# The last eight tiles of layer 0: half of the gamma and beta work on VectorE, the next normalise ahead of the square, and a second bank for the output projection

### What does this kernel compute?

```python
# layer 0
q, k, v = query @ Wq + bq, key_in @ Wk + bk, key_in @ Wv + bv      # 16 heads of 32
scores = clip((0.5 * mask + 0.5) * (q @ k.T / sqrt(32)), -50, 50)
context = softmax(scores) @ v
resid = query + context @ Wo + bo
x = (resid - mean(resid)) * rsqrt(var(resid) + 1e-5) * gamma + beta
# layer 1: a Mamba-2 block, then a cross-attention; it begins with
x * rsqrt(mean(x * x) + 1e-5) * norm_w @ in_proj_w                  # ...
```

### What does the change do?

In the last eight tiles (56 to 63), the tiles 57, 59, 61 and 63 have gamma and beta applied by VectorE (with semaphores of their own) instead of GpSimd. For these eight tiles ScalarE's order in a step is normalise, then square of the tile before, instead of square, then normalise. The output projections of tiles 59, 61 and 63 go into the bank QUERY, which the queries used until slot 63, and a projection waits for the residual sum of the last tile that used the same bank.

```diff
+        DRAIN = SLOTS - 8
+        def by_vector(i):
+            return i > DRAIN and (i - DRAIN) % 2 == 1
+        def shifted_at(i):
+            if by_vector(i):
+                return late_shifted, (i - DRAIN) // 2
+            return shifted, sum(not by_vector(j) for j in range(i))
+        def out_bank(i):
+            return QUERY if i > SLOTS - PROJECT and i % 2 else OUT
...
             def project(i):
                 b, q = divmod(i, TQ)
-                w.wait_ge(summed, i - 1)
+                w.wait_ge(summed, i - 1 if out_bank(i - 1) == out_bank(i) else i - 2)
+                if out_bank(i) == QUERY:
+                    w.wait_ge(q_ready, SLOTS - 1)
...
-                    done = mm3(e, ps[:, OUT, :], ...
+                    done = mm3(e, ps[:, out_bank(i), :], ...
...
             def square(i):
                 b, q = divmod(i, TQ)
                 w.wait_ge(rms_ready, b - 1)
-                w.wait_ge(shifted, i)
+                w.wait_ge(*shifted_at(i))
...
-                if 0 <= t - SQUARE < SLOTS:
+                if 0 <= t - SQUARE < DRAIN:
                     square(t - SQUARE)
...
                 if 0 <= t - NORM < SLOTS:
                     normalise(t - NORM)
+                if DRAIN <= t - SQUARE < SLOTS:
+                    square(t - SQUARE)
...
                 if 0 <= t - PROJECT < SLOTS:
                     add_rest(t - PROJECT)
+                if 0 <= t - NORM < SLOTS and by_vector(t - NORM):
+                    i = t - NORM
+                    w.wait_ge(normed, i)
+                    w.wait_ge(gamma_loaded)
+                    w.wait_ge(beta_loaded)
+                    e.tensor_tensor(y[:, i % YR, :], y[:, i % YR, :], gamma[:], ALU.mult).then_inc(late_scaled.sem, 1)
+                    w.wait_ge(late_scaled, (i - DRAIN) // 2)
+                    e.tensor_tensor(y[:, i % YR, :], y[:, i % YR, :], beta[:], ALU.add).then_inc(late_shifted.sem, 1)
...
-                if 0 <= t - NORM < SLOTS:
+                if 0 <= t - NORM < SLOTS and not by_vector(t - NORM):
                     i = t - NORM
                     w.wait_ge(normed, i)
```

More of the change, by code:

```diff
@@ L347, in layer0 @@
         normed, scaled, shifted, squared = (s.one(n) for n in ("normed", "scaled", "shifted", "squared"))
+        late_scaled, late_shifted = s.one("late_scaled"), s.one("late_shifted")
         rms_ready, rinv_log, rinv_guess, rinv_step, rinv_stored = s.one("rms_ready"), s.one("rinv_log"), s.one("rinv_guess"), s.one("rinv_step", 4), s.dma("rinv_stored")
@@ L396, in project @@
                     w.wait_ge(c_low, b * KT + k)
-                    done = mm3(e, ps[:, OUT, :], [c_[:, b % 2, k, q * P:(q + 1) * P] for c_ in cs], [w_[:, k, :] for w_ in wo], k == 0, k == KT - 1)
+                    done = mm3(e, ps[:, out_bank(i), :], [c_[:, b % 2, k, q * P:(q + 1) * P] for c_ in cs], [w_[:, k, :] for w_ in wo], k == 0, k == KT - 1)
                 done.then_inc(projected.sem, 1)
@@ L510, in add_rest @@
                 w.wait_ge(normed, i - RR)
-                e.tensor_tensor(res[:, i % RR, :], ps[:, OUT, :], xb[:, i % XR, :], ALU.add).then_inc(summed.sem, 1)
+                e.tensor_tensor(res[:, i % RR, :], ps[:, out_bank(i), :], xb[:, i % XR, :], ALU.add).then_inc(summed.sem, 1)
                 w.wait_ge(summed, i)
@@ L599, in gpsimd_program @@
                     e.tensor_tensor(y[:, i % YR, :], y[:, i % YR, :], gamma[:], ALU.mult).then_inc(scaled.sem, 1)
-                    w.wait_ge(scaled, i)
+                    w.wait_ge(scaled, shifted_at(i)[1])
                     e.tensor_tensor(y[:, i % YR, :], y[:, i % YR, :], beta[:], ALU.add).then_inc(shifted.sem, 1)
```

### Where does the old version spend its time?

The page is one execution under the profiler, slowest core; times in us unless marked ns, Lnnn a source line. Parts: engine busy times, 40 slices in busy tenths (PEclk is TensorE's granted clock), DMA queues, the critical chain, the costliest instruction groups (busy, mean ns, idle before and its releaser), DMA issues. The chain is left out here.

```text
span 3209.7 us, 48865 instructions
## 1 busy us (share of the span) xinstructions
PE 3000.6 (93%) x17936; PEld 2244.6 (70%) x17936; DVE 2233.5 (70%) x3541; ACT 1509.9 (47%) x3252; POOL 1740.2 (54%) x1605
## 2 busy tenths in 40 slices
PE   8789999993999999999999999999999779999998
PEld 7545555552777777777777777877777666777775
DVE  3278989973877777677767777777777666666643
ACT  2256777764333333333333333333333266666663
POOL 0148899983756765576657656756676511111110
PEclk9989999996999999999999999999999889999999
DMA  5322333331322232223222222322232454444523
GB/s 190 108 68 91 103 110 106 105 128 59 115 81 74 89 113 73 83 89 103 66 100 90 92 70 84 109 86 69 89 115 72 136 154 152 140 140 140 154 81 102
DMA packets 198941, 331.48 MB, mean 103 GB/s; under 512 B 50592, under 2 KB 87072, under 8 KB 198192
## 3 DMA queue, kind: packets, MB, share of 16 engines
q1 hardware_dynamic: 198272, 327.58, 32.1%
q10 hardware_dynamic: 432, 0.79, 0.1%
HBM read 249.98 MB, written 78.32 MB: 102 GB/s over the span
## 5 line engine op out<-in xcount | busy, mean ns | idle before, releaser
L94 PE MATMUL mb_ps<-mb_yh,mb_wih 128*128 128x512 f32 (+1 forms) x1216 | 501.9, 413 | 38.1 <-DVE mb_cv L1108 33.8
L95 PE MATMUL mb_ps<-mb_yl,mb_wih 128*128 128x512 f32 (+1 forms) x1216 | 488.2, 402 | 0.0
L96 PE MATMUL mb_ps<-mb_yh,mb_wil 128*128 128x512 f32 (+1 forms) x1216 | 486.6, 400 | 0.0
L1108 DVE SCALAR_TENSOR_TENSOR mb_cv<-mb_ps,shared,mb_cv 128x511 f32<-128x511 f32 (+2 forms) x480 | 355.9, 741 | 83.8 <-ACT mb_cv L983 70.9
L1264 POOL TENSOR_TENSOR mb_xw<-mb_xp,shared 128x192 f32<-128x192 f32 x256 | 216.7, 863 | 344.7 <-DVE shared L1146 238.5
L1676 POOL TENSOR_TENSOR l_sc<-l_sc,l_rs 128x616 f32<-128x616 f32 x64 | 77.9, 1217 | 513.9 <-DVE l_rs L1654 513.9
L1271 POOL TENSOR_TENSOR shared<-shared,mb_g 128x512 f32<-128x512 f32 x256 | 324.5, 1287 | 0.0
L1146 DVE TENSOR_TENSOR_SCAN shared<-shared,mb_eyes 128x512 f32<-128x512 f32 x256 | 318.4, 1280 | 0.0
L1256 POOL TENSOR_TENSOR shared<-shared 128x512 f32<-128x512 f32 x128 | 166.8, 1303 | 266.1 <-DVE shared L1117 266.1
L94 PEld LDWEIGHTS mb_ps<-mb_yh,mb_wih 128*128 128x128 f32 (+1 forms) x1216 | 227.3, 187 | 105.7 <-DVE mb_cv L1108 42.2
L1277 POOL TENSOR_TENSOR shared<-mb_ct,shared 128x384 f32<-128x384 f32 x256 | 296.5, 1178 | 0.0
(11 more groups left out here) (236 smaller groups left out, 7411.3 us busy)
## 6 DMA issues: line engine op xcount, KB each, us to landing
shared<-scratch_decay SPq DMA_DIRECT2D x128, 512.0 KB, 5.3
shared<-scratch_prefix SPq DMA_DIRECT2D x128, 384.0 KB, 4.1
first_x<-in_xT SPq DMA_DIRECT2D x64, 256.0 KB, 2.7
l_xb<-in_x SPq DMA_DIRECT2D x64, 256.0 KB, 3.1
scratch_y<-l_y SPq DMA_DIRECT2D x64, 256.0 KB, 3.5
mb_y<-scratch_y SPq DMA_DIRECT2D x64, 256.0 KB, 4.7
scratch_o<-mb_y SPq DMA_DIRECT2D x64, 256.0 KB, 4.9
early_o_in<-scratch_o SPq DMA_DIRECT2D x64, 256.0 KB, 5.9
```

The costliest lines, as they stand in the source:

```text
L94: e.matmul(out, w[0], x[0], start=start, stop=False)
L95: e.matmul(out, w[0], x[1], start=False, stop=False)
L96: return e.matmul(out, w[1], x[0], start=False, stop=stop)
L1108: e.scalar_tensor_tensor(out=cv[:, ring, n:S], in0=ps[:, bank, 0:S - n], scalar=cw[:, j, k:k + 1], in1=cv[:, ring, n:S], op0=ALU.mult, op1 ...
```

### What were the times without the change?

| | us |
|---|---|
| median of 3 runs | 3207.15 (3206.7 to 3208.16) |
| the profiled execution, own time | 3211.78 |
| its span in the trace | 3209.7 |
| TensorE busy in the span | 3000.6 (93%) |
| VectorE busy | 2233.5 (70%) |
| GpSimd busy | 1740.2 (54%) |
| ScalarE busy | 1509.9 (47%) |

### What was predicted before the run?

The prediction took one tile after another through ScalarE and GpSimd to bound 40 us at layer 0's end. Saving 4.5 us in the last two pairs and 5.5 before them, 10 us together, gave 3197.2 us, range 3194.0 to 3201.5.

### Faster or slower?

The kernel needs nearly the same time, 0.32% less.

The changed kernel takes 3198.29 us (median of 9 runs, 3193.26 to 3201.5), the kernel before 3207.15 us in the 9 runs beside it. The ratio is 0.9968 with a 95% interval of 0.9959 to 0.9977: 7 to 13 us faster. The profiled execution took 3201.5 us and its span is 3199.5 us, 10.2 less than the span before.

The account below looks back on a forecast made before the run.

Parts of the forecast that it names:

- The bound: End of layer 0, 40 us: one tile after another through ScalarE, GpSimd and ScalarE, about 4.1 us for the last tile.
- The last two pairs of tiles: Last four tiles of layer 0: 6.2 us a pair, two pairs 12.4 instead of 17 us, 4.5 saved.
- The stretch in front: Before the last row's first normalise: variance reached some 3.5 us sooner, that normalise near 739.7 us, 5.5 us saved.
- The second bank: Layer 0's last projections lose their 0.8 us wait for the bank, so the last residual sum is still early enough.
- What reaches the end: Mamba starts behind a barrier, so both savings were to reach the end: 10 us.
- The way to end slower: VectorE holds the last residual sum until tile 57 is scaled, and turns leave pairs no gain: 3209 us; slower: 0.03.

### Why the kernel became faster, and what the prediction had right

The main cause is that two tiles are now under way at once. Before, a tile's normalise stood behind the square of the tile before it, so gamma and beta of one tile, its square and the next normalise followed one another. With the new order the next normalise runs while GpSimd still has the tile before, and with every other tile on VectorE the two tiles of a pair are scaled side by side: the last four tiles took 16.88 us before, 13.14 with the new order alone, 14.42 with the tiles on VectorE but the old order, and 11.18 with both. From the normalise of tile 56 to the first instruction of the Mamba block it took 42.16 us before. With the new order alone it took 35.63, with the tiles on VectorE (and the second bank) but the old order 36.18, and with the whole change 30.74. The order and VectorE's share are worth 6.5 and 6.0 us alone and 11.4 together, so they overlap by only 1.1. GpSimd's waits between its own tiles have not gone: it was busy for 11.06 of 16.88 us in the last four tiles before and is for 7.15 of 11.18 now, where the square of tile 60 still stands ahead of the normalise of tile 62.

Step by step:

- **The bound.** The prediction held that one tile after another through ScalarE, GpSimd and ScalarE bounds the stretch, with TensorE and VectorE silent. For the last four tiles, where both are idle, this is shown by the run that changed only ScalarE's order: they took 13.14 instead of 16.88 us with the same work, and GpSimd's last two, 744.61 against 742.05 us at their gamma, then start 2.56 us apart instead of about 4.1. In the stretch in front TensorE is still busy for 8.55 of 19.70 us.
- **The last two pairs of tiles: the step that was mis-sized.** It put a pair at 6.2 us, of which GpSimd's gamma and beta had 3.5 with their waits on VectorE, and 4.5 us saved. Measured, the four last tiles took 11.18 us after 16.88: 5.6 us a pair, 5.7 saved. VectorE and GpSimd do take turns, as forecast, but only GpSimd's beta has to wait. Its gamma is over, or nearly, when VectorE's tile comes from ScalarE one normalise later. So the turns cost GpSimd 0.48 us in the first pair (beta 1.74 instead of 1.26 us), and its two operations take 3.09 us there (740.66 to 743.75) and 2.93 in the second pair (746.54 to 749.47). The rest of a pair takes 2.5 to 2.6 us, where 2.7 was expected.
- **The stretch in front.** It expected the last row's first normalise 5.5 us earlier; measured from tile 56 it is 5.73. That this is so close is partly luck, as two errors cancel. The variance was to come 3.5 us sooner and came 2.9 sooner (14.14 to 11.27 us behind tile 56's normalise); 0.4 of the difference is GpSimd's beta of tile 58, which took 1.67 us beside VectorE instead of 1.26. From the variance to that normalise 2.0 us were to be gained and 2.9 were: 5.56 us before, 2.70 now. Both causes that it named act there, as this took 4.30 us with the new order alone and 3.94 with the tiles on VectorE but the old order.
- **The second bank.** The prediction counted on it to keep the last residual sum early enough, though it put no microseconds to it. The waits of 0.78 us ahead of the projections did go, but with all projections in one bank, and the rest of the change in place, that sum came only 1.0 us later and the stretch took 13.64 us instead of 13.97: the bank was not needed there, but by little: the last statistics were ready 0.4 us before GpSimd was free. In that run TensorE was granted 0.99 of its clock, with two banks 0.80, so its worth at the lower clock stays open.
- **What reaches the end.** The forecast was 10 us at the barrier and at the end. At the barrier it is 11.4 us, and in the profiled pair 10.2 at the end: the change's trace reached tile 56 0.3 us later, and the rest from the Mamba block on took 2442.96 us instead of 2442.03. Over the six traces this rest lies between 2441.8 and 2444.6 us without order by variant, so a loss of 0.9 us in it says nothing about the change. The median is 8.9 us less, with 7 to 13 in the interval; 10 and 11.4 are both inside it.
- **The way to end slower.** VectorE was to hold the last residual sum behind tile 57, with turns so full that pairs gain nothing. It did hold it, for some 2.2 us: the last projection ended at 731.44 us, VectorE's gamma and beta of tile 57 ran from 732.26 to 733.68 in 0.69 us each, and the sum began at 733.60. But GpSimd reached the variance only at 737.07, so nothing was lost.

The turns of VectorE and GpSimd are what the Trainium skill describes (SBUF — State Buffer, section "SBUF: two separate sides"): a VectorE instruction with two SBUF inputs and a GpSimd instruction that reads SBUF exclude each other, and the loser waits for the whole instruction of the other. The trace agrees: VectorE's gamma of tile 63, 0.69 us when alone, started at 747.52 us, while GpSimd's gamma ran until 747.80, took 0.83 and ended 0.55 us behind it; VectorE's beta of tile 61 took 1.63 and ended 0.54 us behind GpSimd's.

### What carries over to other kernels?

In the drain of a pipeline look at the order of a shared engine's queue first: here a producer stood behind the consumer of the tile before, and swapping the two alone gave 6.5 of the 11.4 us without moving any work. Moving every other tile to an idle engine added 4.9 us to that, although the two engines take turns; the one that took over needs 0.69 us for an operation that takes the other 1.26. When runs reach the changed stretch several microseconds apart, measure from a mark in front of it to a mark behind it, and let the medians only confirm the size.

### What did the runs show of the hardware?

- Small GpSimd operations wait for VectorE as well: in the changed kernel two 128x4 operations, 0.20 and 0.19 us alone, took 0.62 and 0.63 us beside VectorE's gamma and beta of tile 57, nearly as long as such a 128x512 operation of VectorE (0.69).
- The stretch from the end of the last square of layer 0 to the Mamba block took 5.58 to 5.61 us in all six traces, while the time to reach tile 56 differed by 8 us (717.84 to 725.80) and the time from the Mamba block to the end by 2.8. Nearly all of the 8 us is there at the normalise of tile 52 (692.11 to 699.81). So the scatter between executions comes from parts that the change does not touch; what makes it was not traced.
